# Attention stage: guard products on tiles of the array, and a product with v over a head pair's own columns

**Profiler page.** The page is one execution under the profiler, slowest core; times in us unless marked ns, Lnnn a source line. Parts: engine busy times, 40 slices in busy tenths (PEclk is TensorE's granted clock), DMA queues, the critical chain, the costliest instruction groups (busy, mean ns, idle before and its releaser), DMA issues. The chain is left out here.

```text
span 2159.0 us, 54094 instructions
## 1 busy us (share of the span) xinstructions
PE 1807.9 (84%) x15565; PEld 1447.6 (67%) x15565; DVE 1457.6 (68%) x5116; ACT 1295.0 (60%) x3308; POOL 1475.0 (68%) x1776
## 2 busy tenths in 40 slices
PE   1899999999999979999499898886299998888850
PEld 0567666666666759998366666665299998878740
DVE  4577777777777757999589888886366665556520
ACT  1678787778787865555388777775144444434410
POOL 2377777777777765777337766667378777878786
PEclk7899999999999989999699999998599999999985
DMA  3111100000000000000012211112478887777743
GB/s 77 36 33 35 33 10 0 0 0 0 0 0 0 0 2 1 0 0 0 0 36 67 63 57 56 52 57 68 137 155 161 161 161 142 135 136 143 135 51 29
DMA packets 171132, 120.39 MB, mean 56 GB/s; under 512 B 30346, under 2 KB 148194, under 8 KB 170866
## 3 DMA queue, kind: packets, MB, share of 16 engines
q1 hardware_dynamic: 118844, 81.78, 14.0%
q0 software_dynamic: 49088, 35.69, 11.6%
q10 hardware_dynamic: 3078, 1.57, 0.3%
HBM read 74.77 MB, written 46.71 MB: 56 GB/s over the span
## 5 line engine op out<-in xcount | busy, mean ns | idle before, releaser
L1545 POOL DMA_INDIRECT out_dram<-c_yw,c_ids x284 | 463.3, 1631 | 154.5 <-DMA out_dram<-c_yw,c_ids 61.7
L1379 POOL DMA_INDIRECT lists<-b_listed,b_slots x256 | 249.7, 975 | 139.5 <-issue 68.4
L757 POOL TENSOR_TENSOR qm<-qkT,qmask 128x256 f32<-128x256 f32 x256 | 157.0, 613 | 196.3 <-ACT qkT L668 169.8
L725 DVE TENSOR_TENSOR prob<-s_bank,bias_tab 128x1024 f32<-128x1024 f32 x128 | 156.8, 1225 | 93.1 <-PE s_bank L604 93.1
L615 PE MATMUL bank<-vx,prob 128*64 128x144 f32 (+7 forms) x4096 | 186.3, 244 | 0.0
L1477 ACT ACTIVATE c_xT<-s_bank 128x512 f32<-128x512 f32 x71 | 42.5, 598 | 234.4 <-PE s_bank L1444 234.4
L615 PEld LDWEIGHTS bank<-vx,prob 128*64 128x64 f32 x4096 | 173.5, 137 | 13.3
L1012 PE MATMUL s_bank<-b_xT,wT 128*128 128x512 f32 x256 | 139.0, 651 | 25.8 <-ACT b_xT L1111 20.6
L672 ACT ACTIVATE root<-s_bank 128x1024 bf16<-128x1024 f32 x128 | 131.0, 1023 | 45.2 <-PE s_bank L596 45.2
L596 PE MATMUL s_bank<-qm,km 64*128 64x256 f32 x1024 | 147.6, 408 | 0.0
L648 ACT ACTIVATE prob<-prob 128x1024 f32<-128x1024 f32 x128 | 136.1, 1063 | 1.6 <-DVE prob L725 1.6
(11 more groups left out here) (254 smaller groups left out, 4985.9 us busy)
## 6 DMA issues: line engine op xcount, KB each, us to landing
c_rowsin<-lists SPq DMA_DIRECT2D x71, 260.0 KB, 3.2
c_w1e<-in_L_ffn_W_dram SPq DMA_DIRECT2D x71, 256.0 KB
c_w2e<-in_L_ffn_W_dram SPq DMA_DIRECT2D x71, 256.0 KB
c_b2e<-in_L_ffn_b_dram SPq DMA_DIRECT2D x71, 64.0 KB
out_dram<-c_yw,c_ids POOLq DMA_INDIRECT x284
lists<-b_listed,b_slots POOLq DMA_INDIRECT x256, 2.3
xres<-in_x_dram SPq DMA_DIRECT2D x48, 64.0 KB
out_dram<-xres SPq DMA_DIRECT2D x48, 64.0 KB
```

The source lines that it names most:

```text
L725: nc.vector.tensor_tensor(prob[t.slot(4)][:, :], scores[t.slot(2)][:, :], bias_tab[:, kind, :], ALU.add).then_inc(s["sb_ready"], 1)
L757: nc.gpsimd.tensor_tensor(qm[a][:, w, :, :], qkT[a][:, NWIN * w:NWIN * w + NWIN].rearrange("p (o n) -> p o n", o=1).to_broadcast([P, 4, NW ...
L1379: pool.indirect_dma_start(lists, bass.IndirectOffsetOnAxis(ap=slots[t.slot(4)][:, 2 * j + k:2 * j + k + 1], axis=0), listed[t.slot(4)][:, ...
L1545: pool.indirect_dma_start(out, bass.IndirectOffsetOnAxis(ap=ids[t.slot(2 * YW)][:, j:j + 1], axis=0), yw[t.slot(YW)][:, j, :], None, compu ...
```

**Old kernel.**

| what | value |
|---|---|
| time, median of 3 runs | 2170.89 us (2163.66 to 2170.98) |
| the profiled execution | 2160.81 us, span 2159.0 us |
| attention stage, 400 to 700 us: PE, PEld, DVE, ACT, POOL busy | 279.62, 207.47, 221.93, 238.43, 220.38 us of 300 |
| TensorE's granted clock there | 1.00 |
| fold products there, eight a tile | 424, so 53 tiles |

**Computes.**

```python
shifted = jnp.roll(x, (-SS, -SS), axis=(1, 2))
win = shifted.reshape(B, H_ // WS, WS, W_ // WS, WS, C).transpose(0, 1, 3, 2, 4, 5).reshape(-1, N, C)
qkv = (win @ qkv_w.T + qkv_bias).reshape(-1, N, 3, NH, hd).transpose(2, 0, 3, 1, 4)
q, k, v = (qkv[0], qkv[1], qkv[2])
attn = jnp.einsum('bhnd,bhmd->bhnm', _l2n(q), _l2n(k)) * scale
attn = attn + rpb[None]
...
attn = jax.nn.softmax(attn.reshape(-1, NH, N, N), axis=-1)
out = jnp.einsum('bhnm,bhmd->bhnd', attn, v).transpose(0, 2, 1, 3).reshape(-1, N, C)
out = out @ proj_w.T + proj_b
...
x = x + _ln(out, norm1_g, norm1_b)
```

**Patch.** The row sums were eight products with a 128-column weight each, summed into one bank; the weights had one column of ones for each head and window, and `lroot` used 16 partitions. Now four groups of 32 output partitions each take two products with a 32-column weight, and `lroot` covers 128 partitions. The fold was eight products over all 128 rows; now each uses 64 rows, those of the half that holds its groups, and the two halves alternate. The product with v streamed, for head pair j, the columns of pairs j to 7, later products writing over the surplus; now it streams the 18 columns of pair j. The weights for both guard products come in one bf16 load instead of being built by GpSimd and VectorE at the start.

```diff
@@ -96,6 +97,7 @@
     CONSTS[_name] = (_at, _at + _width)
     _at += _width
 CONST_W = _at
+GUARD_W = 4 * P + 2 * 32
 
 
 def shape_constants():
@@ -138,13 +140,19 @@
     table = np.sign(table) * np.log2(np.abs(table) + 1.0) / np.log2(8.0)
     rel = np.ascontiguousarray(table.reshape(-1, 2).T.astype(np.float32))
     put("shift", WS - 1 - np.arange(P)[:, None] % WS == np.arange(WS))
-    half, row = np.arange(P)[None, None, :] // NWIN, np.arange(16)[:, None, None]
-    fold = -2.0 * (row == 2 * np.arange(8)[None, :, None] + half)
+    half, row = np.arange(P) // NWIN, np.arange(P)
+    guard = np.zeros((P, GUARD_W), np.float32)
+    for g in range(4):
+        guard[:, P * g:P * g + P] = -2.0 * (row[:, None] % NWIN == 32 * (g // 2) + 2 * (g % 2) + half[None, :])
+    for k in range(2):
+        of = guard[:, 4 * P + 32 * k:4 * P + 32 * k + 32]
+        of[:, 2 * k], of[:, 2 * k + 1] = half == 0, half == 1
+        of[:, 4:] = 1.0
     pads = np.zeros((PADS, ROW), np.float32)
     pads[:, P + 1] = TOKENS + np.arange(PADS)
     return {"c_pack": c, "c_rel": rel,
             "c_heads": np.ascontiguousarray(np.repeat(np.eye(HEADS, dtype=np.float32), HDIM, axis=1)),
-            "c_guard": np.ascontiguousarray(fold.astype(np.float32)), "c_pads": pads}
+            "c_guard": (guard.view(np.uint32) >> 16).astype(np.uint16), "c_pads": pads}
 
 
 
@@ -250,7 +258,7 @@
         half_col = sb("half_col", [P, CHUNK])
         bias_tab = sb("bias_tab", [P, 4, 2 * 2 * 4 * NWIN])
         qmask = sb("qmask", [P, 4])
-        rowsum, fold = sb("rowsum", [P, 8, P], BF16), sb("fold", [P, 8, P], BF16)
+        guard = sb("guard", [P, GUARD_W], BF16)
         lroot = [sb(f"lroot{i}", [P, P], BF16) for i in range(2)]
         counts = sb("counts", [P, EXPERTS])
         unit_expert = sb("unit_expert", [1, 80], I32)
@@ -323,7 +329,7 @@
             loads += [(raw[:, 11, :], w_lin), (raw[:, 20, :], proj_w), (pack[:, :], c_pack),
                       (wg_sb[:, :], Wg), (b1row[:, :], B1.rearrange("e (f p) -> (e f) p", p=P)),
                       (w1T[:, :], cpb_w1.rearrange("a b -> b a")), (w2row[:, :], cpb_w2),
-                      (rel[:, :], c_rel), (heads[:, :], c_heads), (guard[:, :, :], c_guard),
+                      (rel[:, :], c_rel), (heads[:, :], c_heads), (guard[:, :].bitcast(U16), c_guard),
                       (ls[:, :], logit_scale.rearrange("h a b -> h (a b)"))]
             loads += [(t[:, :], a.partition_broadcast(3)) for t, a in bias_rows.values()]
             loads.append((qk_bias[:, 0:P], q_bias.partition_broadcast(P)))
@@ -384,8 +390,6 @@
                                 nc.vector.memset(vx_heads(v, w, h)[:, :, HDIM:HDIM + 1], 1.0)
                     dve.wait_ge(loaded, 16 * len(loads))
 
-                    dve.wait_ge(guard_zeroed, 4)
-                    nc.vector.tensor_copy(fold[0:16, :, :], guard[:, :, :])
                     nc.vector.tensor_scalar(ls[:, :], ls[:, :], LOG_MAX, None, ALU.min).then_inc(ls_min, 1)
                     nc.vector.tensor_copy(counts[:, :], const("listbase"))
                     nc.vector.tensor_copy(before[:, :], const("before"))
@@ -441,16 +445,7 @@
                 @block.gpsimd
                 def _(pool):
 
-                    nc.gpsimd.memset(ones3[:, :], 1.0).then_inc(ones3_set, 1)
-                    pool.wait_ge(ones3_set, 1)
-                    for i, zeroed in enumerate((fold[:, :, :], lroot[0][:, :], lroot[1][:, :], rowsum[:, :, :])):
-                        nc.gpsimd.memset(zeroed, 0.0).then_inc(guard_zeroed, 1)
-                        pool.wait_ge(guard_zeroed, i + 1)
-                    for g in range(8):
-                        for h in range(2):
-                            nc.gpsimd.memset(rowsum[NWIN * h:NWIN * h + NWIN, g, 2 * g + h:2 * g + h + 1], 1.0).then_inc(guard_zeroed, 1)
-                            pool.wait_ge(guard_zeroed, 5 + 2 * g + h)
-
+                    nc.gpsimd.memset(ones3[:, :], 1.0)
                     pool.wait_ge(loaded, 16 * len(loads))
                     done = 0
                     for name, (row, _) in bias_rows.items():
@@ -563,9 +558,11 @@
                             wait(pe, s["root_ready"], t.count(1, 1))
                             if u := at(LAG["turn_x"]):
                                 wait(pe, s["xT_ready"], u.count(1, 1))
-                            for g in range(8):
-                                mm = nc.tensor.matmul(b_x[:, 384:512], rowsum[:, g, :], root[t.slot(2)][:, P * g:P * g + P],
-                                                      start=(g == 0), stop=(g == 7))
+                            for k in range(2):
+                                for c in range(4):
+                                    g = 2 * c + k
+                                    mm = nc.tensor.matmul(b_x[32 * c:32 * c + 32, 384:512], guard[:, 4 * P + 32 * k:4 * P + 32 * k + 32],
+                                                          root[t.slot(2)][:, P * g:P * g + P], start=(k == 0), stop=(k == 1))
                             mm.then_inc(s["r_done"], 1)
                         if t := at(LAG["qkv"]):
                             wait(pe, s["xT_ready"], t.count(1, 1))
@@ -600,9 +597,11 @@
                             mm.then_inc(s["s_done"], 1)
                         if t := at(LAG["fold"]):
                             wait(pe, s["lroot_ready"], t.count(1, 1))
-                            for g in range(8):
-                                mm = nc.tensor.matmul(scores[t.slot(2)][:, P * g:P * g + P], fold[:, g, :], lroot[t.slot(2)][:, :],
-                                                      start=False, stop=True, skip_group_check=True)
+                            for g in range(4):
+                                for r in range(2):
+                                    half = slice(64 * r, 64 * r + 64)
+                                    mm = nc.tensor.matmul(scores[t.slot(2)][:, 512 * r + P * g:512 * r + P * g + P], guard[half, P * g:P * g + P],
+                                                          lroot[t.slot(2)][half, :], start=False, stop=True, skip_group_check=True)
                             mm.then_inc(s["fold_done"], 1)
                         if t := at(LAG["pv"]):
                             wait(pe, s["p_ready"], t.count(1, 1))
@@ -612,9 +611,8 @@
                                 for w in range(2):
                                     lo = 512 * (j // 4) + 256 * w + NWIN * (j % 4)
 
-                                    mm = nc.tensor.matmul(b_pv[NWIN * w:NWIN * w + NWIN, VB * j:8 * VB],
-                                                          prob[t.slot(4)][:, lo:lo + NWIN],
-                                                          vx[t.slot(8)][:, w, j:, :].rearrange("p j c -> p (j c)"), start=True, stop=True)
+                                    mm = nc.tensor.matmul(b_pv[NWIN * w:NWIN * w + NWIN, VB * j:VB * j + VB],
+                                                          prob[t.slot(4)][:, lo:lo + NWIN], vx[t.slot(8)][:, w, j, :], start=True, stop=True)
                             mm.then_inc(s["pv_done"], 1)
 
                     run_steps(pe, TILES, UNROLL, DEPTH, step)
@@ -649,7 +647,7 @@
                         if t := at(LAG["lroot"]):
                             wait(act, s["r_done"], t.count(1, 1))
                             freed(act, s["fold_done"], t, 2)
-                            nc.scalar.activation(lroot[t.slot(2)][0:16, :], b_x[0:16, 384:512], ACT.Ln, scale=GUARD_SCALE).then_inc(s["lroot_ready"], 1)
+                            nc.scalar.activation(lroot[t.slot(2)][:, :], b_x[:, 384:512], ACT.Ln, scale=GUARD_SCALE).then_inc(s["lroot_ready"], 1)
                         if t := at(LAG["oT"]):
                             wait(act, s["o_turned"], t.count(1, 1))
                             freed(act, s["proj_done"], t, 2)
```

More of the change, by code:

```diff
@@ L26 @@
 U32 = mybir.dt.uint32
+U16 = mybir.dt.uint16
 ALU = mybir.AluOpType
@@ L290, in hybrid_kernel @@
             raw = tmp.enter_context(nc.sbuf_tensor("raw", [P, 21, P], F32))
-            guard = tmp.enter_context(nc.sbuf_tensor("guard", [16, 8, P], F32))
-            guard_zeroed = sem("guard_zeroed")
             w1T = tmp.enter_context(nc.sbuf_tensor("cpb_w1T", [2, P], F32))
@@ L308, in hybrid_kernel @@
             pads_done = sem("pads_done")
-            ones_set, ones3_set = sem("ones_set"), sem("ones3_set")
+            ones_set = sem("ones_set")
             turned, copied = sem("turned"), sem("copied")
```

**Estimate beforehand.** The prediction took loops between engines in the attention stage to bound the kernel: the period falls by about 0.25 us, times 128 tiles 32 us, with setup under 1 us, giving 2,138 us, range 2,115 to 2,160.

**After the run.** New time over old: 1.0257, so slower.

The changed kernel took 2225.23 us (median of 4, 2212.85 to 2229.51) against 2167.56 us of the kernel before: a ratio of 1.0257, 95% interval 1.021 to 1.0304. It is slower, where 2,138 us and "faster" were forecast. The profiled execution took 2225.87 us, with a span of 2224.1 us. Behind experiments 1 to 3, one execution of four of the kernel with filler (2980.48 us) and one of thirteen of the kernel before (6036.66 us) were slow: the medians given there, 2142.87 and 2162.68 us, count them in, the fast ones alone have 2141.54 and 2162.48 us, and the ratios go by the fast ones.

What follows compares the result with a forecast made beforehand.

Steps and rivals of the forecast that it cites:

- loops through other engines: Attention stage: two loops close at TensorE, over ScalarE and over VectorE, and bind more than any product's width.
- its gain mostly turns into longer waits: Product with v, on neither loop: 0.4 to 0.6 us less, mostly turning into longer waits.
- 32 us of gain: Attention stage: period falls by about 0.25 us, times 128 tiles 32 us.
- The lengths of the blocks: TensorE: row sums and fold fall to 0.2 to 0.3 us each, product with v to 0.8 to 1.1 us.
- The rival: Row sums on 32-column tiles: drains make them 0.2 us longer, kernel about 2,195 us; slower given chance 0.07.
- The gain at a full clock: Attention stage: tile period falls by about 0.25 us, 32 us over 128 tiles.
- Two loops: Attention stage: row sums shorten the first loop by about 0.22 us, fold the second by about 0.28 us.
- one from the scores over ScalarE to the row sums: Scores, root, norms, xT, row sums, qkv product, turns, scores: shortened by about 0.22 us.
- one from the fold over VectorE to the turn of o: Fold, prob, qk_n, vx, o_n, turn of o_n, scores, fold: shortened by about 0.28 us, little slack besides.
- The setup: Start of the kernel: doing without the fold's copy gives under 1 us.

Runs made afterwards that it cites:

- experiments 1 to 3: Changed kernel plus five unread products a tile, 2142.87 us; changed kernel with product with v as before, 2142.56 us; kernel before with only that product narrowed, 2170.55 us.

**Why the prediction was wrong.**

**The main cause is TensorE's clock, and it was not among the ways in which the prediction could fail.** The change takes work off TensorE in each tile (the busy time of 100 to 700 us went from 558.87 to 506.99 us), while the tile's period is set by loops through ScalarE and VectorE. The granted clock of 100 to 700 us was 1.00 before and 0.87 after, in stretches at 2.4 GHz and stretches at 1.2 GHz. At 2.4 GHz a tile of the changed kernel took 5.44 us; at 1.2 GHz the scores alone took 2.08 instead of 1.14 us, and a tile of which about half ran at 1.2 GHz took 6.79 us. The kernel took 2225.23 us against 2167.56 us. Five useless products a tile, 0.65 us of work in the gap, with nothing else touched, brought the clock back to 1.00 and the time from 2225.23 to 2142.87 us. Streaming the surplus columns in the product with v again, with the guard products left on tiles, did the same: clock 1.00 and 2142.56 us.

**That the kernel is bound by loops through other engines, so that shorter products bring less than their length: right.** At the full clock a tile took 5.44 us with the narrow product with v and 5.43 us with the wide one. **The step that failed comes right behind it:** the prediction said of the product with v that "its gain mostly turns into longer waits", put the price of these waits at nothing, and added 32 us of gain as if the clock were given. The narrow product alone, on the kernel before, took the clock to 0.98 and the time from 2162.68 to 2170.55 us, and on top of the shorter guard products it took the clock from 1.00 to 0.87 and the time from 2142.56 to 2225.23 us.

**The lengths of the blocks: nearly right.** Forecast were 0.2 to 0.3 us for the row sums and the fold and 0.8 to 1.1 us for the product with v; measured at 2.4 GHz were 0.24, 0.32 and 1.11 us, so the last two came out just above. Against the kernel before, the row sums gave 0.20 us a tile (forecast 0.22) and the fold 0.23 us (forecast 0.28). The Trainium skill, TensorE: Matmul & The Clock Gate, Part 3, says that small products on different tiles of the array run at the same time; the eight row sums, 0.44 us before and 0.24 us on 32-column tiles, agree. Their weight loads shrank too, from 0.46 to 0.15 us a tile, and no run here separates the two.

**The rival, that every change of tile shape costs a drain and makes the row sums 0.2 us longer: it didn't happen.** The row sums became 0.20 us shorter. The kernel with the five useless products had every tiled shape of the change and took 2142.87 us. That the kernel came out slower, as this rival had it, has another cause.

**The gain at a full clock, 0.25 us a tile and 32 us in all: right in direction, too large.** It was 0.16 us a tile. With the guard products on tiles and the wide product with v, the kernel gained 20.1 us (2162.68 to 2142.56 us). Two loops were named as if they bound nearly equally, one from the scores over ScalarE to the row sums, one from the fold over VectorE to the turn of o. The fold alone gave 15.4 us and the row sums alone 3.9 us, so the loop over VectorE bound and the one over ScalarE had slack; why the row sums alone gave even 3.9 us stays open. The missing term, as the timelines read, is a third loop: scores, root and rnorm on ScalarE, qk_n to o_n on VectorE, turns, scores, which has neither guard product on it. VectorE's stretch from o_n to the next prob became 0.33 us shorter, but qk_n then had to wait for rnorm and came 0.17 us later after prob. This third loop is read from the timelines of the kernel before and of the one with tiled guard products; no run took it apart. The setup, put at under 1 us, gave nothing that can be seen: the first product with v starts at 79.1 us before and 79.4 us after.

**What stays open:** what it is about the missing work that brings the clock down. That taking work off TensorE did it, and giving work back undid it, is shown; that standing still is what counts is not. The time in which TensorE was busy doesn't settle it: the kernel with only the guard products on tiles was at 1.00 with TensorE busy 527.45 of 600 us, and the one with only the narrow product with v at 0.98 with 532.82 of 600 us. What the runs do show is that the clock fell in just the two kernels that had the narrow product with v and nothing in its place.

**What to carry to other kernels.**

Where TensorE is nearly always busy but other engines set the period, shorten only the products that lie on a loop; look at the granted clock after every such step, and if it falls, give TensorE back work it can do in its gap, or leave the wasteful product in. The busy share alone won't tell: of two kernels here the busier one was the one whose clock fell. Before adding up the gains of several loops, look for the loop that contains none of the shortened pieces: its length is the floor.

**What the runs showed of the hardware that was not expected.**

- In the changed kernel the clock fell at about 431 us though no gap of TensorE in the tile before was longer than 0.56 us; it had stood still for 0.92 us in the 5.44 us of that tile. With tiled guards and the wide product with v, a gap of 0.85 us came up ahead of the turn of x and the clock stayed at 1.00:

```profile
503.16 1.46 PE L614 MATMUL bank<-vx,prob 128*64 128x144 f32 x32
505.47 0.32 PE L552 MATMUL bank<-pack,x_in 128*128 128x128 f32 x1 [0.85 <-ACT x_in L628]
```

- Products with weights full of zeros and small constants, read by nobody, held the clock as well as the surplus columns did: 1.00 over 600 us with either.
- The product with v streams less than a quarter of its columns now (16 times 18, or 288, against 1,296) and still takes 1.11 of 1.46 us: 32 records, 35 ns each. Its weight loads, which did not change in number or size, were busy for 1.01 of that in the changed kernel:

```profile
500.56 1.01 PEld L614 LDWEIGHTS bank<-vx,prob 128*64 128x64 f32 x32
```
